# Gate integers of the quantised feed-forward stage: from VectorE to GpSimd

## The chip, the cores and the metric

The kernel runs as one program on all 8 NeuronCores of one Trainium2 chip. Each core has its own sequencers for TensorE (PE; its weight loads are listed apart as PEld), VectorE (DVE), ScalarE (ACT), GpSimd (POOL) and SyncE (SP, which here issues DMAs). The engines share the on-chip memory SBUF and meet only at semaphores. The metric is the time of one execution on the device in microseconds, on the slowest core; of several runs the median is given.

## The reference

Two layers, each an attention over a context and then a feed-forward part, on 32 sequences of 100 rows of 256 numbers. The change lies in the first feed-forward part alone, which quantises every intermediate result with one scale for the whole tensor:

```python
def act_qdq(x):
    qmax = 2.0 ** (ACT_BITS - 1) - 1.0            # 16 bits
    scale = jnp.maximum(jnp.max(jnp.abs(x)) / qmax, 1e-12)
    return jnp.clip(jnp.round(x / scale), -qmax - 1.0, qmax) * scale

x = act_qdq(x)
up = act_qdq(x @ lpbq_dequant(w_up).T)
gate = act_qdq(x @ lpbq_dequant(w_gate).T)
sig = fixed_qdq_u16(jax.nn.sigmoid(gate))
gate = act_qdq(gate * sig)
o = act_qdq(gate * up)
return o @ lpbq_dequant(w_down).T
```

A scale needs the greatest magnitude of a whole tensor, so each `act_qdq` parts the work into a part before the maximum is known and a part after it. Every core computes the gate and up parts for all 32 sequences, so that no core needs another's maximum; the last product, by `w_down`, is then done for its own four sequences alone.

## The kernel before

`stage_ffn` is written engine by engine: each engine has one list of instructions in a fixed order, and semaphores, counted up by the producers, are all that holds it back. There is no scheduler. The 3200 rows are taken in NG = 8 groups (t) of 400 columns; features lie on the 128 partitions, in FC = 6 tiles.

First TensorE makes the gate product for all groups, and ScalarE brings it to SBUF (`gate`). VectorE takes the maxima, computes the gate's scale and signals `gate_scaled`. Then the stretch begins that this text is about. TensorE makes the up product, and beside it the gate is worked on in CH = 16 chunks k of 128 x 1200 numbers, two for each group. For one chunk these steps follow each other:

- the gate's integers `gi` (int16): gate times `inv`, rounded by the conversion. Chunks 0, 1, 4, 8 and 12 are made by ScalarE (line 1237), the others by VectorE (line 1333, in `integers_of_gate`)
- from chunk 2 on, the magnitudes' integers `ga`, by ScalarE (line 1239)
- the sigmoid of `gi`, written over the chunk's place in `gate`, by ScalarE (line 1242)
- the sigmoid's integers `sq` (uint16), by VectorE (line 1340)
- the product of `gi` (or `ga`) and `sq`, back into `gate`, with its greatest value, by VectorE (line 1325; lines 1320 and 1322 for chunks 0 and 1)

Between the chunks ScalarE brings the up product out of PSUM (line 1227, three instructions for a group, two tiles each), and VectorE takes each group's maximum of it (line 1314, `maxima`). On VectorE, group t is: two chunks (`gated`), then `maxima(1, t)`. In ScalarE's list a sigmoid stands behind the first and the second `out` of a group.

`gi` lies in a ring of RING = 3 places: two are in the tile `t_w_gate`, one in `t_w_up`. A place is free once the sigmoid and the product of the chunk three before have read it (`sg_ready`, `gs_ready`). `gated(k)` calls `integers_of_gate(k + 1)` first, so VectorE makes a chunk's integers one chunk ahead. The call `halves` gives both operands an outermost dimension of two.

GpSimd has two instructions in this stage, the high and low part of `w_down` (lines 1413, 1415), once TensorE is done with the gate weights. SyncE waits for the second one (`down_low`) before it loads the next stage's operands.

When the last product is done, VectorE takes the maxima of all statistics (lines 1377, 1378), goes once over TensorE to spread them over the partitions, and computes the next scales. Only then does the next part of the stage start.

Of the kernel before, what the change touches and what calls it, by code (L numbers as in the profile page):

```python
# [18 lines left out]
ALU = mybir.AluOpType  # L19
# [43 lines left out]
def wait_from_one(eng, semaphore, value):  # L63

    if value > 0:
        eng.wait_ge(semaphore, value)
# [1048 lines left out]
def stage_ffn(nc, ap, dram, keep, ffw, w_gate, xnT, up, split, gate, o_own, sc, late, early, early_loaded):  # L1115
# [3 lines left out]
    with ExitStack() as ctx:  # L1119
# [12 lines left out]
        CH = PER * NG  # L1132
        chunk = lambda y, k: y[:, R * (k % PER):R * (k % PER) + R, cols(k // PER)]

        halves = lambda t: t.rearrange("p c (h n) -> p h c n", h=2)
# [5 lines left out]
        RING = 3  # L1141
        gi, ga, sq = places[:RING], places[RING + 1:2 * RING + 1], [places[n].bitcast(U16) for n in (RING, 2 * RING + 1)]

        def spent(k, half):

            if k < 2:
                return places[2 * half + k]
            words = gate[:, :, :].bitcast(I16)
            first = 2 * GT * ((k - 2) // PER) + half * GT
            return words[:, R * (k % PER):R * (k % PER) + R, first:first + GT]  # L1150

        go, uo = [[spent(k, half) for k in range(CH)] for half in range(2)]
        loaded = [sem(f"loaded{t}") for t in range(NG)]
        down_high, down_low = sem("down_high"), sem("down_low")
        BANKS = 6
        spread_mm = sem("spread_mm")
        (part_max, all_max, chain, scaled, rounded, xi_ready, x_high, xq_ready, mm, out_ready, maxed,
         w_high, w_low, gate_scaled, gi_act, gi_dve, sg_ready, sq_ready, ga_ready, gs_ready, gs_max, both_scaled, go_ready,
         uo_act, uo_dve, o_ready, o_max) = [sem(n) for n in (
             "part_max", "all_max", "chain", "scaled", "rounded", "xi", "x_high", "xq", "mm", "out",  # L1160
             "maxed", "w_high", "w_low", "gate_scaled", "gi_act", "gi_dve", "sg", "sq", "ga", "gs", "gs_max", "both_scaled", "go",
             "uo_act", "uo_dve", "o", "o_max")]
        M = 2 * FC
        FIRST = FC * NG
# [4 lines left out]
        gi_by_act = lambda k: k < PER or k % 4 == 0  # L1169
        gi_by = lambda act, k: sum(gi_by_act(n) == act for n in range(k + 1))  # L1170

        with nc.Block() as block:
            @block.sync
            def _(sp):
                for t in range(NG - 1):
                    sp.dma_start(x(t), dram["xn1T"][:, :, G * t:G * (t + 1), :].rearrange("c p b n -> p c (b n)"))\
                        .then_inc(loaded[t], 16)

                sp.wait_ge(rounded, G)
                sp.dma_start(early["wf"], ap["wf"].rearrange("(c p) n -> p c n", p=128)).then_inc(early_loaded["wf"], 16)  # L1180
                sp.wait_ge(down_low, 1)
                sp.dma_start(early["x1"], dram["x1"].rearrange("b n d -> n b d")).then_inc(early_loaded["x1"], 16)
                sp.dma_start(early["wq"], ap["wq1"].rearrange("(c p) n -> p c n", p=128)).then_inc(early_loaded["wq"], 16)
                sp.wait_ge(mm, 2 * FIRST)
                for first, n, width in BIAS_ROWS:
                    sp.dma_start(early["bias"][first:first + n, :, 0:width], shifted_line(dram["line"], first, n, width))\
                        .then_inc(early_loaded["bias"], 16)
# [28 lines left out]
            @block.scalar  # L1216
            def _(act):
                def high(t):
                    act.wait_ge(xi_ready, t + 1)
                    nc.scalar.copy(xq(group(0, t), 0), x(group(0, t))).then_inc(x_high, 1)  # L1220

                def out(phase, t, m):

                    j = FIRST * phase + FC * t + m

                    act.wait_ge(mm, FIRST + FC * (t + 1) if phase and m else j + 2)
                    nc.scalar.activation((gate, up)[phase][:, m:m + 2, cols(group(phase, t))], P_[:, j % BANKS:j % BANKS + 2, 0:GT],  # L1227
                                         ACT.Abs if phase and t else ACT.Copy, scale=sc["scale"][:, 0:1]).then_inc(out_ready, 1)

                def sigmoid(k):  # L1230
                    u = k % RING
                    if k == 0:
                        act.wait_ge(gate_scaled, 1)

                    wait_from_one(act, gs_ready, k - RING + 1)
                    if gi_by_act(k):
                        nc.scalar.activation(gi[u], chunk(gate, k), ACT.Copy, scale=sc["inv"][:, 1:2]).then_inc(gi_act, 1)
                    if k >= PER:
                        nc.scalar.activation(ga[u], chunk(gate, k), ACT.Abs, scale=sc["inv"][:, 1:2]).then_inc(ga_ready, 1)
                        act.wait_ge(ga_ready, k - PER + 1)  # L1240
                    act.wait_ge(gi_act if gi_by_act(k) else gi_dve, gi_by(gi_by_act(k), k))
                    nc.scalar.activation(chunk(gate, k), gi[u], ACT.Sigmoid, scale=sc["scale"][:, 1:2]).then_inc(sg_ready, 1)

                high(0)
                high(1)
                for t in range(NG):
                    for m in range(0, FC - 2, 2):
                        out(0, t, m)
                    if t + 2 < NG:
                        high(t + 2)  # L1250
                    out(0, t, FC - 2)
                    if t == 1:
                        nc.scalar.copy(w_up[0][:, :], ffw["w_up"][:, :]).then_inc(w_high, 1)
                    if t == 2:
                        nc.scalar.activation(sc["part"][:, 4:5], keep["neg_half"][:, 0:1], ACT.Sigmoid)
                for t in range(NG):
                    for j in range(FC // 2):
                        out(1, t, 2 * j)
                        if t > 0 and j < PER:
                            sigmoid(PER * (t - 1) + j)  # L1260
                for j in range(PER):
                    sigmoid(PER * (NG - 1) + j)
                act.wait_ge(both_scaled, 1)
                for k in range(CH):

                    wait_from_one(act, go_ready, k - 1)
                    nc.scalar.activation(go[k], chunk(gate, k), ACT.Copy, scale=sc["inv"][:, 3:4]).then_inc(go_ready, 1)
                    if turn(k) == BY_ACT:
                        nc.scalar.activation(uo[k], chunk(up, k), ACT.Copy, scale=sc["inv"][:, 2:3]).then_inc(uo_act, 1)

            @block.vector
            def _(dve):
# [52 lines left out]
                        dve.tensor_tensor_reduce(own, sizes, right, 1.0, 0.0, ALU.mult, ALU.max,  # L1325
                                                 sc["stat2"][:, k:k + 1]).then_inc(ready, 1)

                def integers_of_gate(k):
                    if k < CH and not gi_by_act(k):

                        wait_from_one(dve, sg_ready, k - RING + 1)
                        wait_from_one(dve, gs_ready, k - RING + 1)
                        dve.tensor_scalar(halves(gi[k % RING]), halves(chunk(gate, k)), sc["inv"][:, 1:2], None, ALU.mult).then_inc(gi_dve, 1)

                def gated(k):
                    u = k % RING
                    integers_of_gate(k + 1)
                    dve.wait_ge(sg_ready, k + 1)
                    wait_from_one(dve, gs_ready, k - 1)
                    dve.tensor_scalar(halves(sq[k % 2]), halves(chunk(gate, k)), 65536.0, 65535.0, ALU.mult, ALU.min).then_inc(sq_ready, 1)  # L1340
                    if k >= PER:
                        dve.wait_ge(ga_ready, k - PER + 1)
                    dve.wait_ge(sq_ready, k + 1)
                    product(k, gi[u], sq[k % 2], ga[u], chunk(gate, k), gs_ready, gs_max)
# [27 lines left out]
                for j in range(PER):  # L1372
                    gated(PER * (NG - 1) + j)
# [36 lines left out]
            @block.gpsimd  # L1410
            def _(pool):
                pool.wait_ge(mm, FIRST)
                pool.tensor_copy(w_gate[0][:, :], ffw["w_down"][:, :]).then_inc(down_high, 1)
                pool.wait_ge(down_high, 1)
                pool.tensor_tensor(w_gate[1][:, :], ffw["w_down"][:, :], w_gate[0][:, :], ALU.subtract)\
                    .then_inc(down_low, 1)


def stage_own(nc, ap, out, dram, keep, ffw, w_down, o_own, sc, early, early_loaded, stored):
# [545 lines left out]
def program(nc, ap, out):  # L1965
# [9 lines left out]
    with ExitStack() as ctx:  # L1975
# [4 lines left out]
        with ExitStack() as ffn:  # L1980
# [38 lines left out]
            with nc.sbuf_tensor("up", [128, FC, B * T], F32) as up, nc.sbuf_tensor("gate", [128, FC, B * T], F32) as gate:  # L2019
                stage_ffn(nc, ap, dram, keep, ffw, w_gate, xnT, up, split, gate, o_own, sc, late, early, early_loaded)  # L2020
# [58 lines left out]
```

## Time and profile before

| | us |
|---|---|
| median of 3 runs | 638.76 (637.15 to 641.18) |
| the profiled execution's own time | 639.59 |
| its span on the slowest core, core 6 | 637.5 |
| spans of the eight cores | 630.9 to 637.5 |
| busy: TensorE / VectorE / ScalarE / GpSimd | 489.8 / 461.3 / 413.2 / 179.8 |

The span is the time from the first to the last instruction of a core, and the rest of the execution's time lies around it. Busy times are means over stages that have different limits; what a change in one stretch is worth is to be read from that stretch. All times in the rows below are microseconds from the span's start on core 6. VectorE's instructions overlap a little at their ends, so the cost of one is best read from its start to the next one's start.

### The profile page before, as it was taken

What the parts mean: (1) busy time and instruction counts of PE and PEld (TensorE: products, weight loads), DVE (VectorE), ACT (ScalarE), POOL (GpSimd) and SP (SyncE); (2) the same over time, 40 slices, a digit from 0 to 9 for tenths busy, and PEclk for the clock granted to TensorE, in tenths of its full rate; (3) what the DMA queues carried; (4) which work ended last, traced back from release to release, by engine and by line L of the source; (5) the groups of instructions that cost most, each with busy time, mean ns of one, the idle gap of its engine ahead of it and who ended that gap; (6) DMA issues with size and microseconds to landing.
All of it is one profiled execution on the core that took longest, in us unless ns stands there. A gap on an engine that the chain in (4) does not pass through costs nothing. (4 is left out here: it accounts for less than half of the span.)

```text
span 637.5 us, 13357 instructions; the slowest of 8 cores (630.9 to 637.5 us)
## 1 busy us (share of the span) xinstructions
PE 489.8 (77%) x4835; PEld 420.3 (66%) x4835; DVE 461.3 (72%) x1047; ACT 413.2 (65%) x715; POOL 179.8 (28%) x227
## 2 busy tenths in 40 slices
PE   3748999989999999889991999998820027688884
PEld 3635887778888888777760999997710027356662
DVE  4635588998888887657664586499998975577972
ACT  4224677677887878776651475489985964277561
POOL 2313215768577766312221000300000002150000
PEclk9786899999999999999996899999985559558997
DMA  5898768767576657641735400100033025576000
GB/s 154 161 200 162 174 148 200 200 163 158 144 162 147 159 125 154 144 79 52 134 63 113 145 0 1 35 8 1 1 80 94 0 45 111 95 126 139 8 9 13
DMA packets 48108, 65.42 MB, mean 103 GB/s; under 512 B 15494, under 2 KB 44523, under 8 KB 46091
## 3 DMA queue, kind: packets, MB, share of 16 engines
q1 hardware_dynamic: 46555, 63.29, 45.9%
q10 hardware_dynamic: 1488, 1.29, 0.7%
q8 instruction: 39, 0.64, 0.5%
q14 instruction: 26, 0.21, 0.1%
HBM read 46.57 MB, written 17.95 MB: 101 GB/s over the span
## 5 line engine op out<-in xcount | busy, mean ns | idle before, releaser
L933 DVE TENSOR_REDUCE b_S<-b_S 100x8 f32<-100x800 f32 x64 | 63.6, 994 | 28.5 <-PE b_S L548 28.5
L745 ACT CAST b_qs<-b_ST 16x400 bf16<-16x400 f32 x128 | 56.0, 483 | 40.5 <-PE b_ST L575 39.8
L754 ACT ACTIVATE b_p<-b_ST 100x400 f32<-100x400 f32 x128 | 57.3, 500 | 7.3 <-PE b_ST L548 6.5
L73 PE MATMUL c_P<-up,late 128*128 128x400 f32 x288 | 54.8, 347 | 6.6 <-ACT up L1227 6.6
L73 PEld LDWEIGHTS c_P<-up,late 128*128 128x128 f32 x288 | 51.8, 188 | 9.4 <-ACT up L1227 9.3
L73 PE MATMUL c_P<-up,w_gate_high 128*128 128x400 f32 x192 | 52.3, 354 | 4.4 <-DVE up L1309 4.4
L1091 POOL TENSOR_TENSOR b_rstd<-b_ve,neg_half 100x1 f32<-100x1 f32 x32 | 17.9, 558 | 112.4 <-DVE b_ve L994 112.4
L545 PE MATMUL b_S<-b_pad_rhs,ones_ident 101*100 101x400 bf16 x128 | 44.5, 348 | 5.3 <-issue 5.3
L548 PEld LDWEIGHTS b_S<-b_ks,b_qs 96*100 96x100 bf16 x512 | 44.0, 131 | 6.5
L548 PEld LDWEIGHTS b_ST<-b_qs,b_ks 112*100 112x100 bf16 x512 | 43.0, 128 | 6.2
L548 PE MATMUL b_S<-b_ks,b_qs 96*100 96x100 bf16 x512 | 46.1, 214 | 0.0
L548 PE MATMUL b_ST<-b_qs,b_ks 112*100 112x100 bf16 x512 | 45.3, 211 | 0.0
L545 PE MATMUL b_ST<-causal_rhs,b_pad_lhs 101*100 101x400 bf16 x128 | 43.7, 342 | 0.5 <-ACT b_qs L745 0.5
L78 PE MATMUL c_P<-ident,part 128*128 128x128 f32 x5 | 1.9, 422 | 54.2 <-DVE part L1402 32.8
L1851 DVE CUSTOM_DVE_ANT_0 h_biased<-h_S,late 100x361 f32<-100x361 f32 x64 | 32.3, 527 | 14.5 <-PE h_S L1582 13.5
L73 PEld LDWEIGHTS c_P<-up,w_gate_high 128*128 128x128 f32 x192 | 37.0, 196 | 4.7 <-DVE up L1309 4.6
L1944 POOL TENSOR_TENSOR h_rstd<-h_ve,neg_half 100x1 f32<-100x1 f32 x4 | 2.6, 647 | 126.1 <-DVE h_ve L109 126.1
L78 PEld LDWEIGHTS c_P<-ident,part 128*128 128x128 f32 x5 | 0.8, 181 | 55.3 <-DVE part L1402 33.2
L1227 ACT ACTIVATE gate<-c_P,scale 128x800 f32<-128x800 f32 x24 | 22.3, 928 | 22.8 <-PE c_P L73 22.8
L73 PE MATMUL c_P<-up,w_gate_low 128*128 128x400 f32 x96 | 34.0, 354 | 0.0
L597 PE MATMUL b_O<-b_p,b_va 100*17 100x100 f32 x1024 | 28.9, 254 | 0.0
L1779 ACT ACTIVATE h_p<-h_p 121x600 f32<-121x600 f32 x24 | 16.9, 704 | 18.0 <-DVE h_p L1870 17.9
(330 smaller groups left out, 1573.7 us busy)
## 6 DMA issues: line engine op xcount, KB each, us to landing
b_qs<-scratch_q SPq DMA_DIRECT2D x16, 400.0 KB, 7.7
scratch_k<-b_kp SPq DMA_DIRECT2D x8, 600.0 KB, 5.5
b_ks<-scratch_k SPq DMA_DIRECT2D x8, 600.0 KB, 7.2
scratch_q<-b_qp SPq DMA_DIRECT2D x7, 600.0 KB, 3.7
b_ks<-scratch_k SPq DMA_DIRECT2D x8, 400.0 KB, 8.8
b_qs<-scratch_q SPq DMA_DIRECT2D x16, 200.0 KB, 5.1
scratch_xn1T<-xnT SPq DMA_DIRECT2D x28, 100.0 KB
up<-scratch_xn1T SPq DMA_DIRECT2D x7, 400.0 KB, 7.3
```

The source lines that it names most:

```text
L73: last = nc.tensor.matmul(out, left[a](c), right[b](c), start=(n == 0), stop=(n == len(terms) - 1))
L78: return nc.tensor.matmul(out, in_, ident, start=True, stop=True, is_transpose=True)
L545: nc.tensor.matmul(out[0:T, 0:4 * T], lhs, rhs[:, :, :].rearrange("p a n -> p (a n)"), start=True, stop=False, skip_group_check=True)
L548: last = nc.tensor.matmul(out[0:T, j * T:(j + 1) * T], left(heads + j), right(heads + j), start=False, stop=True, skip_group_check=True)
L597: last = nc.tensor.matmul(OP[r:r + DV, g * T:(g + 1) * T], va[t // G % VSLOTS][0:T, t % G, head, :], p[2 * h + j // QUARTER][:, j % QUARTE ...
L745: nc.scalar.copy(qs[t // G % 2][STACK:ROWS, HALF * h + 4 * b:HALF * h + 4 * b + 4, t % G * T:(t % G + 1) * T], ST[(4 * t + 2 * h) % len(ST ...
L754: nc.scalar.activation(p[r][:, :, :].rearrange("p j n -> p (j n)"), ST[n % len(ST)][0:T, 0:4 * T], ACT.Exp).then_inc(p_ready, 1)
L933: dve.tensor_reduce(top.rearrange("p (a j) -> p a j", a=2), SC[:, :, 0:4 * T].rearrange("p a (j n) -> p a j n", n=T), AX_X, ALU.max)\
L1091: pool.tensor_tensor(rstd[:, :], ve[:, :], keep["neg_half"][0:T, 0:1], ALU.pow).then_inc(pow1, 1)
L1227: nc.scalar.activation((gate, up)[phase][:, m:m + 2, cols(group(phase, t))], P_[:, j % BANKS:j % BANKS + 2, 0:GT], ACT.Abs if phase and t ...
L1779: nc.scalar.activation(p[i % NP][:, :, :], p[i % NP][:, :, :], ACT.Exp).then_inc(p_ready, 1)
L1851: dve.tensor_tensor_reduce(biased[j % 2][:, :], SC[j % 2][:, 0:S], bias[0:T, HALF * h + j, 0:S], 1.0, -3.0e38, ALU.add, ALU.max, top[h][:, ...
```

## The change

GpSimd makes the gate integers that VectorE made: chunks 2, 3, 5, 6, 7, 9, 10, 11, 13, 14 and 15. Its list has them in one loop behind its two instructions on `w_down`, with the same two waits for the ring's place, and a wait for its own instruction before. `integers_of_gate` and its call are gone from VectorE; ScalarE waits for the semaphore `gi_pool` in place of `gi_dve`. GpSimd's form takes the chunk as it lies, without `halves`.

```diff
-                    act.wait_ge(gi_act if gi_by_act(k) else gi_dve, gi_by(gi_by_act(k), k))
+                    act.wait_ge(gi_act if gi_by_act(k) else gi_pool, gi_by(gi_by_act(k), k))
...
-                def integers_of_gate(k):
-                    if k < CH and not gi_by_act(k):
-
-                        wait_from_one(dve, sg_ready, k - RING + 1)
-                        wait_from_one(dve, gs_ready, k - RING + 1)
-                        dve.tensor_scalar(halves(gi[k % RING]), halves(chunk(gate, k)), sc["inv"][:, 1:2], None, ALU.mult).then_inc(gi_dve, 1)
-
                 def gated(k):
                     u = k % RING
-                    integers_of_gate(k + 1)
                     dve.wait_ge(sg_ready, k + 1)
...
                 pool.tensor_tensor(w_gate[1][:, :], ffw["w_down"][:, :], w_gate[0][:, :], ALU.subtract)\
                     .then_inc(down_low, 1)
+                pool.wait_ge(down_low, 1)
+                pool.wait_ge(gate_scaled, 1)
+                for k in range(CH):
+                    if not gi_by_act(k):
+                        wait_from_one(pool, sg_ready, k - RING + 1)
+                        wait_from_one(pool, gs_ready, k - RING + 1)
+                        wait_from_one(pool, gi_pool, gi_by(False, k) - 1)
+                        pool.tensor_scalar(gi[k % RING], chunk(gate, k), sc["inv"][:, 1:2], None, ALU.mult).then_inc(gi_pool, 1)
```

On VectorE, the third group of the stretch (chunks 2 and 3 between two maxima), before (-) and after (+). A row has the line, the operation, what it writes and reads, and the size; line numbers behind the removed function fall by eight, and line 1332 is line 1340 of before:

```order
 L1314 TENSOR_REDUCE stat<-up 128x1
-L1333 TENSOR_SCALAR t_w_gate<-gate,inv 128x2x3x200
-L1340 TENSOR_SCALAR t_w_up<-gate 128x2x3x200
+L1332 TENSOR_SCALAR t_w_up<-gate 128x2x3x200
 L1325 ISA gate,stat<-o_own,t_w_up 128x3x400
 L1325 ISA stat 128x1
-L1340 TENSOR_SCALAR o_own<-gate 128x2x3x200
+L1332 TENSOR_SCALAR o_own<-gate 128x2x3x200
 L1325 ISA gate,stat<-o_own 128x3x400
 L1325 ISA stat 128x1
 L1314 TENSOR_REDUCE stat<-up 128x1
```

The gate integers between the maximum and the sigmoid's integers are gone; the rest keeps its order. In all of the stretch VectorE loses eleven rows like that one.

On GpSimd, the whole of its list in this stage after the change:

```order
+L1405 CAST w_gate_high<-t_w_down 128x1536
+L1407 TENSOR_TENSOR w_gate_low<-t_w_down,w_gate_high 128x1536
+L1416 TENSOR_SCALAR t_w_up<-gate,inv 128x1200
+L1416 TENSOR_SCALAR t_w_gate<-gate,inv 128x1200
+L1416 TENSOR_SCALAR t_w_up<-gate,inv 128x1200
+L1416 TENSOR_SCALAR t_w_gate<-gate,inv 128x1200 x4
+L1416 TENSOR_SCALAR t_w_up<-gate,inv 128x1200
+L1416 TENSOR_SCALAR t_w_gate<-gate,inv 128x1200
+L1416 TENSOR_SCALAR t_w_up<-gate,inv 128x1200
+L1416 TENSOR_SCALAR t_w_gate<-gate,inv 128x1200
```

The first two rows are the old ones; behind them stand eleven multiplications by `inv`, in the chunks' order. The other engines' lists are unchanged.

## Rows read from the trace of the kernel before

**Rows 1.** Busy time by stretch: length, then each engine's us (x instructions), granted clock, DMA.
```profile
445.00:460.00 15.00, 12.41 (x66) 11.42 (x65) 14.42 (x17) 14.59 (x15) 0.00 (x0) 1.00 0.00 1
```

**Rows 2.** Waits from 414 to 487: engine, tile, line <- releaser: total, times, longest.
```profile
ACT gate L1242 <- DVE t_w_gate L1333: 3.2, 3, 1.9
ACT gate L1242 <- DVE t_w_up L1333: 0.3, 1, 0.3
```

**Rows 3.** Timeline of VectorE: start, us, line, operation, out<-in, xcount [idle before <-releaser].
```profile
418.76 1.41 DVE L1320 TENSOR_TENSOR gate<-t_w_gate,t_w_up 128x1200 f32<-128x1200 int16 x1
...
422.27 0.78 DVE L1340 TENSOR_SCALAR o_own<-gate 128x1200 uint16<-128x1200 f32 x1
...
425.85 2.64 DVE L1314 TENSOR_REDUCE stat<-up 128x1 f32<-128x2400 f32 x1
428.41 0.83 DVE L1333 TENSOR_SCALAR t_w_gate<-gate,inv 128x1200 int16<-128x1200 f32 x1
429.16 0.78 DVE L1340 TENSOR_SCALAR t_w_up<-gate 128x1200 uint16<-128x1200 f32 x1
430.09 1.41 DVE L1325 CUSTOM_DVE_ANT_0 gate<-o_own,t_w_up 128x1200 f32<-128x1200 int16 x1 [0.15 <-DVE t_w_up L1340]
431.42 0.08 DVE L1325 DVE_READ_ACCUMULATOR2_ANT stat<- 128x1 f32 x1
...
482.93 0.08 DVE L1325 DVE_READ_ACCUMULATOR2_ANT stat<- 128x1 f32 x1
```

**Rows 4.** Timeline of ScalarE: the sigmoids of chunks 13 and 15.
```profile
470.83 1.30 ACT L1242 ACTIVATE gate<-t_w_gate,scale 128x1200 f32<-128x1200 int16 x1
...
478.59 1.30 ACT L1242 ACTIVATE gate<-t_w_gate,scale 128x1200 f32<-128x1200 int16 x1 [1.95 <-DVE t_w_gate L1333]
```

**Rows 5.** Groups of GpSimd by line and form: xcount | busy us, mean ns | idle before.
```profile
L139 POOL TENSOR_SCALAR q_w_gate<-q_w_gate 128x384 f32<-128x384 f32 x4 | 6.1, 1514 | 0.1
L1415 POOL TENSOR_TENSOR w_gate_low<-t_w_down,w_gate_high 128x1536 fp32r<-128x1536 f32 x1 | 3.5, 3515 | 0.1
L1047 POOL TENSOR_SCALAR b_off<-b_off 100x4 f32<-100x4 f32 x8 | 1.9, 243 | 0.7
L1413 POOL CAST w_gate_high<-t_w_down 128x1536 fp32r<-128x1536 f32 x1 | 1.5, 1472 | 65.8 <-PE c_P L73 65.8
```

**Rows 6.** Timelines of both engines near 559; two lines' durations, ns min/median/max.
```profile
558.76 1.47 DVE L1935 TENSOR_TENSOR h_bias_low<-late,h_bias_high 121x600 fp32r<-121x600 f32 x2
558.88 2.61 POOL L1489 CAST h_ks<-select 16x1444 bf16<-16x1444 f32 x1
560.60 0.90 DVE L1862 SCALAR_TENSOR_TENSOR h_minus<-h_top,h_minus 100x8 bf16<-100x8 f32 x1
...
L1862 DVE SCALAR_TENSOR_TENSOR h_minus<-h_top,h_minus x8: 163/164/897, 549.8 to 609.9; 100x8 bf16<-100x8 f32 x8
L1489 POOL CAST h_ks<-select x6: 1384/1388/2606, 557.4 to 565.9; 16x1444 bf16<-16x1444 f32 x6
```

**Rows 7.** Timelines of VectorE and GpSimd near 17, and an earlier instruction of line 837.
```profile
9.59 0.69 DVE L837 SCALAR_TENSOR_TENSOR wq_low<-q_w_down,wq_high 128x512 fp32r<-128x512 f32 x1
...
16.45 0.99 DVE L842 TENSOR_TENSOR b_kp<-b_krest,b_kp 128x800 bf16<-128x800 f32 x1
16.45 1.38 POOL L1057 COPY b_pad_rhs<-causal_rows 100x400 bf16<-100x400 bf16 x1
17.36 1.01 DVE L837 SCALAR_TENSOR_TENSOR wv_low<-q_w_down,wv_high 128x512 fp32r<-128x512 f32 x1
```

**Rows 8.** Timelines of VectorE and GpSimd near 135, and line 120 at 100.
```profile
100.60 0.19 DVE L120 TENSOR_SCALAR scale_w_gate<-scale_w_gate 128x48 f32<-128x48 f32 x1
...
133.90 1.74 DVE L118 TENSOR_REDUCE scale_w_down<-q_w_down 128x48 f32<-128x1536 f32 x1
134.31 1.71 POOL L1063 TENSOR_TENSOR b_qp<-b_qrest,b_qp 128x800 bf16<-128x800 f32 x1
135.67 0.38 DVE L120 TENSOR_SCALAR scale_w_down<-scale_w_down 128x48 f32<-128x48 f32 x1
```

More of the change, by code:

```diff
@@ L1157, in stage_ffn @@
         (part_max, all_max, chain, scaled, rounded, xi_ready, x_high, xq_ready, mm, out_ready, maxed,
-         w_high, w_low, gate_scaled, gi_act, gi_dve, sg_ready, sq_ready, ga_ready, gs_ready, gs_max, both_scaled, go_ready,
+         w_high, w_low, gate_scaled, gi_act, gi_pool, sg_ready, sq_ready, ga_ready, gs_ready, gs_max, both_scaled, go_ready,
          uo_act, uo_dve, o_ready, o_max) = [sem(n) for n in (
              "part_max", "all_max", "chain", "scaled", "rounded", "xi", "x_high", "xq", "mm", "out",
-             "maxed", "w_high", "w_low", "gate_scaled", "gi_act", "gi_dve", "sg", "sq", "ga", "gs", "gs_max", "both_scaled", "go",
+             "maxed", "w_high", "w_low", "gate_scaled", "gi_act", "gi_pool", "sg", "sq", "ga", "gs", "gs_max", "both_scaled", "go",
              "uo_act", "uo_dve", "o", "o_max")]
```

## The prediction, made before the result was known

> **What bounds the stage now.** I read the views from the stage inward. The table of stretches comes first: from 445 to 460 us VectorE is busy 14.42 of 15 us and ScalarE 14.59, while GpSimd does nothing [rows 1]. So two engines are full there, and freeing one of them alone can give only what the other one leaves. The list of waits says how much that is: ScalarE's sigmoids waited for VectorE's integers 3.2 us in three waits and 0.3 us in a fourth [rows 2]. TensorE waits for ScalarE in this stretch and does not set its length.
>
> The timeline of VectorE gives the unit of time [rows 3]. By start-to-start distances, a maximum of the up product takes 2.56 us (425.85 to 428.41), a chunk of gate integers 0.75, the sigmoid's integers (line 1340) 0.93 with the wait behind them, and a product 1.33. From the second maximum at 425.85 to the last product's end at 483.01 are 57.16 us. The sum fits: 7 maxima of 2.56, 14 chunks of 0.93 + 1.33 and 10 gate integers of 0.75 make 17.9 + 31.6 + 7.5 = 57.1. Here VectorE simply runs from one instruction to the next; this walk is what ends the stage, since the statistics after it need the last product.
>
> **What the change removes.** Eleven gate integers leave VectorE, not ten: chunks 2, 3, 5, 6, 7, 9, 10, 11, 13, 14 and 15. Chunk 2's stood ahead of 425.85, and what follows it there waited for the sigmoid of chunk 1 anyway, so it is worth nothing. The other ten are worth 10 x 0.75 = 7.5 us of VectorE's walk. Could the stage take all of it? No: with no cost on GpSimd the end is set by ScalarE. The waits before the sigmoid of chunk 13 (3.5 less the 1.95 us one before the last sigmoid [rows 2, 4]) are 1.6 us. That sigmoid would end at 472.13 - 1.6 = 470.5, and behind it stand a chunk (2.26), a maximum (2.56) and two chunks (4.52) of VectorE: the end is 479.9. So the whole change can give at most **3.1 us**, 0.5% of the run. A gain of more than 1% is out of reach.
>
> **What it adds: price of one instruction.** GpSimd gets eleven multiplications of 1200 f32 elements by a per-partition scalar, to int16. No row shows that form there. The nearest is the same operation on the same engine: 384 elements with two arithmetic steps take 1.51 us [rows 5]; a tiny one takes 0.24 [rows 5], so an element costs 3.3 ns. The upper bound keeps that rate although one step falls away: 1200 x 3.3 ns + 0.24 = **4.2 us**. The lower bound is a plain copy on GpSimd, 1.47 us for 1536 elements [rows 5], so 1.15 us for 1200, or **1.3** with a scalar to fetch. Between them: if a copy's share is 0.96 ns an element, each arithmetic step costs (3.3 - 0.96) / 2 = 1.2 ns, and one step makes 2.1 ns, 2.8 us in all. The two-input subtraction on GpSimd scales to the same: 3.52 us x 1200 / 1536 = 2.75 [rows 5]. I take **2.75 us**.
>
> The Trainium skill (GPSIMD Engine Reference, section 4.1, Engine selection) calls one-input elementwise work on GpSimd roughly line-rate; by that the instruction would be near the lower bound and the change about -1.4 us, as rival C has it. The 3.3 ns per element of the two-step row speak against it for this operation, which is why I do not take it.
>
> **Room in the ring.** Chunk k's integers may start when product k - 3 has freed the slot, and the sigmoid of k comes three chunks of some 4.1 us behind that one. Eleven instructions of 2.75 us are 30 us in a stage of 70. By itself, then, GpSimd is early enough, even at 4.2 us. Nothing else is queued behind its waits in this stage: its two older instructions (lines 1413 and 1415) stay ahead, so SyncE's loads are released as before, and the next stage's first GpSimd work comes much later.
>
> **What it costs VectorE.** GpSimd and VectorE stand in each other's way, and rows show it in both directions. At 558.88 a GpSimd cast took 2.61 us where it otherwise takes 1.39, because two VectorE subtractions with both inputs in SBUF were running [rows 6]. In return a VectorE instruction of 0.16 us, issued at 560.60, took 0.90: it ended at 561.50, so it did its own work from 561.33, 0.15 us before the cast's end at 561.49 [rows 6]. So a GpSimd instruction keeps VectorE out for its length less 0.15 us. A VectorE operation with one SBUF input waits too, when it runs at two elements a cycle: 48 elements took 0.38 us instead of 0.19 behind a GpSimd instruction [rows 8]. A reduction does not: the same GpSimd instruction ran its 1.71 us undisturbed beside the VectorE reduction that started at 133.90 [rows 8].
>
> So maxima (line 1314) are free cover, and line 1340 and the products (line 1325) are not. Now the order on both engines. For even k the slot comes free with an odd product, and a maximum follows: GpSimd runs under 2.56 us of cover, and the next VectorE instruction waits max(0, d - 0.15 - 2.45), d being the price of one; at 2.75 that is 0.15, three times (chunks 6, 10, 14). For odd k the slot comes free with an even product, and the other sigmoid's integers follow at once on VectorE. GpSimd's request arrives while they run, gets in when they end, and the odd product, which starts 0.14 us behind them, waits d - 0.15 - 0.14 = 2.46 us. That happens for chunks 5, 7, 9, 11, 13, 15: six products. That GpSimd gets in between two VectorE instructions is seen at 16.45: its copy, issued with VectorE's 0.99 us subtraction, ended at 17.83, and the next VectorE instruction took 1.01 us instead of 0.69 [rows 7].
>
> Chunk 3's integers start at about 420.3, when product 0 has ended (418.76 + 1.41), and hold off line 1340 of chunk 1, which stood at 422.27 [rows 3], until 422.9: 0.6 us later (d - 2.1).
>
> **Sum.** -7.5 + 6 x 2.46 + 3 x 0.15 + 0.6 = **+8.3 us**. ScalarE does not add to it: VectorE's walk becomes the longer one by then, and ScalarE waits. The profiled execution took 639.59 us, 0.83 above the median of the runs; it would become 647.9, and the median **647.1**.
>
> **Rivals.**
> - **A, the forecast** (one instruction between 2 and 3.3 us, products blocked): +2.7 to +14. The sign turns at d = 1.54, where six waits eat the 7.5 us; 1% (6.4 us, about what a measurement of this kernel tells from no change) is passed at d = 2.53. Chance 0.42.
> - **B, the two-step rate holds**: d = 4.2 gives -7.5 + 6 x 3.91 + 3 x 1.6 + 2.1 = +22.9, so 661.7. For it: it is the only rate that rows show for this operation. Against: one arithmetic step fewer. Chance 0.25.
> - **C, not slower**: GpSimd runs near its copy rate, d = 1.3, and the six waits shrink to 1.0 us each: -7.5 + 6.1 = -1.4, so 637.4; with no blocking at all -3.1, so 635.7. It decides below d = 1.54. For it: the cast row at 0.96 ns an element. Against: the two-step row. Chance 0.20.
> - **D, VectorE keeps the way**: GpSimd does not get in between line 1340 and its product, as its cast at 558.88 did not get in between two subtractions that followed each other without a gap [rows 6]. Then odd chunks too slip under the next maximum; in three of them two instructions must share one (5.5 - 0.15 - 2.56 = 2.8 us over): -7.5 + 3 x 2.8 + 0.1 = +1.0, so 639.8. Against it: here VectorE is idle 0.15 us between the two [rows 3]. Chance 0.13.
>
> **Numbers.** The time of A is 647.1. The range goes from 636 (most of C) to 662 (B), which leaves out some 2 in 10. Faster by over 1%: 0.02, as only something not seen here could do it. Slower by over 1%: all of B and about two thirds of A, 0.53. Within 1%: 0.45, made of C, D and the lower part of A.
>
> **What would show it.** In the new profile, line 1416 has GpSimd's duration; subtract the waits by taking its shortest. Line 1325 should show six products of about 3.9 us instead of 1.41 (recorded either as a longer product or as idle time before it), at chunks 3, 5, 7, 9, 11, 13, and the maxima should keep 2.65. From the second maximum to the last product should be 64.8 us instead of 57.2. If the shortest of line 1416 is under 1.6, C is right; if it is near 4.2, B is. If the products stay at 1.41 with GpSimd instructions lying under maxima, it is D. If ScalarE's sigmoids wait long for line 1416 while VectorE's products stay short, my account of the ring was wrong.

## The result and the profile after

The changed kernel takes 649.76 us (median of 5 runs, 648.08 to 651.14) where the kernel before, run beside it, takes 637.92 us. The ratio is 1.0174 [1.015, 1.0199]: **11.8 us slower**. The profiled execution took 651.14 us. Some executions run in a slower state with a lower granted clock; the ratios, here and below, compare only the others, with those of the kernel before run beside them, and give a 95% interval in brackets.

I compare the two traces by one stretch of this stage, since nothing outside it changed: from the small VectorE instruction that writes `unit` (line 1355 now) to the end of the last product's accumulator read. It is 72.20 us before and 83.92 us after (medians over the eight cores; after, all lie between 83.91 and 83.94). The difference of 11.72 us is all of the loss but a tenth of a microsecond. I call this length "the stretch" in all that follows.

The timeline of VectorE in the changed kernel, core 2 (start, duration, engine, line, operation, tiles; in brackets the idle time before and what ended it). Line 1332 makes the sigmoid's integers, 1325 is the product, 1314 a maximum:

```profile
423.04 2.03 DVE L1332 TENSOR_SCALAR o_own<-gate 128x1200 uint16<-128x1200 f32 x1 [0.65 <-ACT gate L1242]
...
427.87 2.64 DVE L1314 TENSOR_REDUCE stat<-up 128x1 f32<-128x2400 f32 x1
430.43 0.78 DVE L1332 TENSOR_SCALAR t_w_up<-gate 128x1200 uint16<-128x1200 f32 x1
431.36 1.41 DVE L1325 CUSTOM_DVE_ANT_0 gate<-o_own,t_w_up 128x1200 f32<-128x1200 int16 x1 [0.16 <-DVE t_w_up L1332]
...
432.70 0.78 DVE L1332 TENSOR_SCALAR o_own<-gate 128x1200 uint16<-128x1200 f32 x1
433.62 3.99 DVE L1325 CUSTOM_DVE_ANT_0 gate<-o_own 128x1200 f32<-128x1200 int16 x1
...
437.54 2.64 DVE L1314 TENSOR_REDUCE stat<-up 128x1 f32<-128x2400 f32 x1
440.10 1.63 DVE L1332 TENSOR_SCALAR t_w_up<-gate 128x1200 uint16<-128x1200 f32 x1
```

And GpSimd's instructions of the same time:

```profile
421.11 3.32 POOL L1416 TENSOR_SCALAR t_w_gate<-gate,inv 128x1200 int16<-128x1200 f32 x1 [5.75 <-DVE gate L1320]
432.94 3.73 POOL L1416 TENSOR_SCALAR t_w_up<-gate,inv 128x1200 int16<-128x1200 f32 x1 [8.51 <-DVE stat L1325]
437.77 3.32 POOL L1416 TENSOR_SCALAR t_w_gate<-gate,inv 128x1200 int16<-128x1200 f32 x1 [1.11 <-DVE stat L1325]
```

Read the two lists side by side. The gate integers of 0.83 us that stood behind the maxima and elsewhere [rows 3] are gone. In their place other VectorE instructions have grown, and each of them lies over a GpSimd instruction:

- The product of chunk 2 at 431.36 takes its usual 1.41 us. The product of chunk 3 at 433.62 takes 3.99: a wait of 2.58 recorded as length. GpSimd's instruction was issued at 432.94 while line 1332 ran, and ended at 436.67. It took 0.41 longer than its shortest; if all of that lay ahead, it began its own 3.32 us at 433.35. The product ended at 437.61, so, reckoned in the same way, it did its own work from 436.20.
- The maximum at 437.54 keeps its 2.64 us beside the GpSimd instruction of 437.77. Line 1332 behind it takes 1.63 instead of 0.78.
- Line 1332 of chunk 1, at 423.04, takes 2.03: it stood under the GpSimd instruction of 421.11, and lost 1.25.

The groups of the two lines show how often (the form with `o_own` alone is the seven odd chunks' products, whose two operands both lie in that tile; the three numbers are the shortest, middle and longest in ns):

```profile
L1416 POOL TENSOR_SCALAR t_w_gate<-gate,inv x7: 3318/3723/3729, 421.1 to 483.8; 128x1200 int16<-128x1200 f32 x7
L1325 DVE CUSTOM_DVE_ANT_0 gate<-o_own x7: 1408/3986/3987, 433.6 to 494.1; 128x1200 f32<-128x1200 int16 x7
```

Six of these products waited. The sum of what was lost: 6 x 2.58 = 15.5 (products), 3 x 0.85 = 2.55 (line 1332 behind a maximum), 1.25 (line 1332 of chunk 1), less the 7.5 that left VectorE: **+11.8 us**, against 11.72 measured.

The busy shares don't show this. The table of stretches (busy time and instructions of TensorE, its weight load, VectorE, ScalarE and GpSimd, then the granted clock, the DMA share and GB/s):

```profile
445.00:460.00 15.00, 10.58 (x50) 9.91 (x49) 14.71 (x10) 11.68 (x12) 7.97 (x3) 0.89 0.00 1
```

VectorE counts as busy for 14.71 of 15 us, even more than before [rows 1], but it gets 10 instructions done where it got 17 before; a good part of that time is waiting. ScalarE fell from 14.59 to 11.68. The waits in the stage, us in total, times and longest:

```profile
ACT gate L1242 <- POOL t_w_gate L1416: 7.0, 4, 2.6
...
ACT gate L1242 <- POOL t_w_up L1416: 3.8, 2, 2.6
```

ScalarE's sigmoids now wait 10.8 us for GpSimd, where 3.2 us in three waits and a fourth of 0.3 stood before [rows 2]. That invites a second story, which the experiments had to separate from the first.

### The profile page after: what moved, and what is told of

It reads as the page before. It is cut to its first block and busy times, and to the rows that moved or that the text cites. A ratio compares the mean times of both kernels' runs of the same rounds, so it can differ in the third digit from the quotient of the medians.

```text
span 649.2 us, 13358 instructions; the slowest of 8 cores (642.4 to 649.2 us)
## 1 busy us (share of the span) xinstructions
PE 493.3 (76%) x4835; PEld 424.0 (65%) x4835; DVE 472.8 (73%) x1036; ACT 413.5 (64%) x715; POOL 217.9 (34%) x238
## 5 line engine op out<-in xcount | busy, mean ns | idle before, releaser
L73 PE MATMUL c_P<-up,late 128*128 128x400 f32 x288 | 57.4, 359 | 10.0 <-ACT up L1227 10.0
L73 PEld LDWEIGHTS c_P<-up,late 128*128 128x128 f32 x288 | 54.7, 198 | 12.4 <-ACT up L1227 12.3
L1851 DVE CUSTOM_DVE_ANT_0 h_biased<-h_S,late 100x361 f32<-100x361 f32 x64 | 32.3, 528 | 13.9 <-PE h_S L1582 12.6
L1227 ACT ACTIVATE gate<-c_P,scale 128x800 f32<-128x800 f32 x24 | 22.3, 928 | 22.9 <-PE c_P L73 22.9
L1416 POOL TENSOR_SCALAR t_w_gate<-gate,inv 128x1200 int16<-128x1200 f32 x7 | 24.9, 3552 | 24.5 <-DVE stat L1325 16.4
L1314 DVE TENSOR_REDUCE stat<-gate 128x1 f32<-128x2400 f32 x8 | 21.2, 2652 | 9.5 <-ACT gate L1227 9.5
```

Source lines behind the costliest of these rows:

```text
L73: last = nc.tensor.matmul(out, left[a](c), right[b](c), start=(n == 0), stop=(n == len(terms) - 1))
L1314: dve.tensor_reduce(sc["stat"][:, phase, t:t + 1], (gate, up)[phase][:, :, cols(group(phase, t))], mybir.AxisListType.XY, ALU.max, apply_a ...
L1416: pool.tensor_scalar(gi[k % RING], chunk(gate, k), sc["inv"][:, 1:2], None, ALU.mult).then_inc(gi_pool, 1)
L1851: dve.tensor_tensor_reduce(biased[j % 2][:, :], SC[j % 2][:, 0:S], bias[0:T, HALF * h + j, 0:S], 1.0, -3.0e38, ALU.add, ALU.max, top[h][:, ...
```

## The experiments

**Theory 1** (the prediction's): GpSimd's instruction keeps VectorE's line 1332 and products out while it runs, and VectorE's walk sets the end. **Theory 2**: GpSimd is simply too slow or too late for the ring of three, so ScalarE waits and everything behind it; the long products go with it and are not its cause. **Theory 3**: the loss comes from the dependence on GpSimd's data, not from its running.

### Only chunks whose slot comes free ahead of a maximum

In e1 and e2 VectorE keeps its `integers_of_gate` for the chunks that are not in the list.

```diff
+        ON_POOL = (2, 6, 10, 14)
+        gi_sem = lambda k: gi_act if gi_by_act(k) else gi_pool if k in ON_POOL else gi_dve
...
-                    if not gi_by_act(k):
+                    if k in ON_POOL:
```

> GpSimd makes only the even chunks 2, 6, 10 and 14; VectorE makes the seven odd ones as before the change. Theory 1 (GpSimd's instructions keep VectorE's line 1332 and its products waiting, and that alone costs the time): an even chunk starts with a maximum and costs VectorE 0.85 us where it ends past it, against 0.75 us of integers saved, so 3 x 0.85 - 3 x 0.75 = +0.3 us against the kernel before (range -1.5 to +2), and no product of about 4 us. Theory 2 (GpSimd is simply too slow and late, and ScalarE's sigmoids wait for it, whichever chunk it makes): the cost goes by the number of chunks, 4/11 of 11.8 = +4.3 us.

Measured: the stretch is 72.30 us, +0.10 against before; the time's ratio is 1.0025 [0.9986, 1.0063]. The products are all short:

```profile
L1327 DVE CUSTOM_DVE_ANT_0 gate<-o_own x7: 1408/1409/1411, 431.4 to 480.7; 128x1200 f32<-128x1200 int16 x7
```

On balance four of the eleven moved instructions cost nothing, as theory 1 says. They lie under maxima, and the VectorE instruction behind three of these waits 0.8 us, about what each of them takes off VectorE. Here that is VectorE's own gate integers, which come first behind the maximum.

### Only the odd chunks

```diff
+        ON_POOL = (3, 5, 7, 9, 11, 13, 15)
```

> GpSimd makes only the odd chunks 3, 5, 7, 9, 11, 13 and 15; VectorE makes the four even ones. Theory 1: six products wait 2.58 us, line 1332 of chunk 1 waits 1.25 us, seven times 0.75 us are saved: 15.5 + 1.25 - 5.25 = +11.5 us against the kernel before (range 9 to 13), nearly the whole cost of the change. Theory 2: 7/11 of 11.8 = +7.5 us.

Measured: 84.12 us, +11.92; ratio 1.019 [1.0141, 1.0238]. The whole loss is in these seven, and the products show it:

```profile
L1327 DVE CUSTOM_DVE_ANT_0 gate<-o_own x7: 1408/3902/3984, 435.6 to 495.6; 128x1200 f32<-128x1200 int16 x7
```

The stretch is 0.2 us longer than with the whole change. Chunk 2's integers, which VectorE keeps, wait here for GpSimd: 2.83 us at 423.57 instead of 0.83, and this 2.0 stands where theory 1 put 1.25 for line 1332. Theory 2 had +7.5 here.

### The odd chunks, one product later

The same seven chunks, with a wait for one product more, so that GpSimd starts together with a maximum. It starts more than 2 us later, so theory 2 has to make it worse.

```diff
-                        wait_from_one(pool, gs_ready, k - RING + 1)
+                        wait_from_one(pool, gs_ready, k - 1)
```

> As the run with the odd chunks alone, but each GpSimd instruction also waits for the product of the chunk two before (not three before), an odd one, so that it starts together with a maximum. Same work on GpSimd, started later. Theory 1: no product waits; seven times line 1332 behind a maximum waits 0.85 us, seven times 0.75 us are saved: +0.7 us against the kernel before (range -1 to +3). Theory 2: GpSimd is later still, so it is slower than the run with the odd chunks, +11.5 us or more.

Measured: 72.06 us, -0.14 against before and -12.06 against e2; ratio 0.998 [0.9957, 1.0002]. A wait more on GpSimd took away the whole loss. The timeline of both engines on core 5 at one chunk:

```profile
429.13 2.65 DVE L1316 TENSOR_REDUCE stat<-up 128x1 f32<-128x2400 f32 x1
429.36 3.32 POOL L1426 TENSOR_SCALAR t_w_up<-gate,inv 128x1200 int16<-128x1200 f32 x1 [5.12 <-DVE stat L1327]
...
431.69 1.63 DVE L1342 TENSOR_SCALAR t_w_up<-gate 128x1200 uint16<-128x1200 f32 x1
433.47 1.41 DVE L1327 CUSTOM_DVE_ANT_0 gate<-o_own,t_w_up 128x1200 f32<-128x1200 int16 x1
```

And the group of products, shortest, middle and longest in ns:

```profile
L1327 DVE CUSTOM_DVE_ANT_0 gate<-o_own x7: 1408/1408/1410, 427.8 to 477.6; 128x1200 f32<-128x1200 int16 x7
```

GpSimd's 3.32 us run beside the maximum and hold line 1342 behind it by 0.85 us; the products keep 1.41. Theory 2 falls. Six such holds of 0.85 make 5.1 us, and the seven integers of 0.75 that left VectorE are worth 5.25: the difference is the -0.14 measured.

### GpSimd's work without its data being needed

The kernel before, in which VectorE still makes all its integers, plus eleven GpSimd multiplications of the same form and size at the same points into a tile of their own. Nobody reads the tile and nobody waits for it.

```diff
+        spare = ctx.enter_context(nc.sbuf_tensor("spare", [128, N], I16))
...
+                    wait_from_one(pool, sg_ready, k - RING + 1)
+                    wait_from_one(pool, gs_ready, k - RING + 1)
+                    wait_from_one(pool, idle_work, n)
+                    pool.tensor_scalar(spare[:, :], w_gate[0][:, 0:N].bitcast(F32), sc["inv"][:, 1:2], None, ALU.mult).then_inc(idle_work, 1)
```

> The kernel before, with VectorE making its eleven chunks of integers as ever; GpSimd in addition makes eleven multiplications of the same form and size at the points of the change (same waits), from an operand and into a tile of 1200 int16 that nothing else uses. No engine waits for them. Theory 1 (the shared way to SBUF): VectorE is kept waiting as in the change and saves nothing; six waits of about 2.6 us, three of 0.85 and one of 1.25 make +16 to +19 us of the stage against the kernel before. Theory 3 (VectorE's long products come from data or ring places that GpSimd holds): nothing depends on GpSimd here, so within 1 us of the kernel before.

Measured: 91.69 us, +19.5; ratio 1.0307 [1.0257, 1.0357]. GpSimd's and VectorE's timelines:

```profile
437.50 3.73 POOL L1424 TENSOR_SCALAR spare<-w_gate_high,inv 128x1200 int16<-128x1200 f32 x1 [9.93 <-DVE stat L1326]
...
438.19 3.99 DVE L1326 CUSTOM_DVE_ANT_0 gate<-o_own 128x1200 f32<-128x1200 int16 x1
```

```profile
425.44 2.76 DVE L1334 TENSOR_SCALAR t_w_up<-gate,inv 128x1200 int16<-128x1200 f32 x1
```

The product waits the same 2.58 us for an instruction that has nothing to do with it: other input, other output, and no semaphore of GpSimd's that VectorE waits for. Theory 3 falls. So semaphores are not all that holds VectorE back here: GpSimd's running does it without one. The loss is 0.5 us more than the upper figure of what was expected. The terms named there add up to 19.3 already. Beyond them, chunk 2's gate integers (line 1334, the second fence) are held by 1.93 us, where line 1341 behind them was expected to be held by 1.25; other holds are some hundredths shorter.

### The same places, a short GpSimd instruction

If GpSimd's running is the price, a shorter instruction at the same place must pay less. A copy to int16 stands in for the multiplication, so the scaling of these eleven chunks is left out.

```diff
-                        pool.tensor_scalar(gi[k % RING], chunk(gate, k), sc["inv"][:, 1:2], None, ALU.mult).then_inc(gi_pool, 1)
+                        pool.tensor_copy(gi[k % RING], chunk(gate, k)).then_inc(gi_pool, 1)
```

> The change as it is, with a plain copy to int16 on GpSimd in place of the multiplication by the scale (the scaling of eleven chunks is left out). By the copy row a copy of 1200 elements takes 1.15 to 1.3 us. Theory 1: the six products wait about 0.7 to 0.9 us each, nothing ends past a maximum: 6 x 0.8 - 7.5 = -2.7 us against the kernel before, with -3.1 as the limit that ScalarE sets (range -3.5 to -1). Theory 2 says the same sign, but ScalarE's waits for GpSimd, 10.7 us in the changed kernel, must be gone. If neither holds and blocking is not a matter of GpSimd's duration, the time stays near the changed kernel's, +8 to +12 us.

Measured: 70.16 us, -2.03; ratio 0.9931 [0.9892, 0.9969]. The groups:

```profile
L1416 POOL CAST t_w_gate<-gate x7: 1187/1188/1622, 416.9 to 467.1; 128x1200 int16<-128x1200 f32 x7
...
L1325 DVE CUSTOM_DVE_ANT_0 gate<-o_own x7: 1408/2158/2161, 428.2 to 476.2; 128x1200 f32<-128x1200 int16 x7
```

Four of the products wait 0.75 us instead of 2.58; at the other two places line 1332 comes late behind its sigmoid and is held instead, by 0.9 us (1.66 at 451.16, 1.68 at 467.29). The change turns from a loss into a small gain. So rival C of the prediction described a real kernel, only with another instruction than the one the change has.

### The work divided

GpSimd makes chunk 2 whole and two thirds (800 of 1200 elements) of seven other chunks, one under each maximum; VectorE makes the rest of these, and chunks 5, 9 and 13 whole.

```diff
+        WHOLE, SPLIT = (2,), (3, 6, 7, 10, 11, 14, 15)
...
+                        wait_from_one(pool, gs_ready, k - RING + 1 + k % 2)
+                        pool.tensor_scalar(gi[k % RING][:, 0:b, :], chunk(gate, k)[:, 0:b, :], sc["inv"][:, 1:2], None, ALU.mult).then_inc(gi_pool, 1)
```

> One GpSimd instruction for each maximum, cut to two of a chunk's three tiles (800 of 1200 elements): chunks 3, 6, 7, 10, 11, 14 and 15, the odd ones after the product of the chunk two before; VectorE makes the third tile and all of chunks 5, 9 and 13; GpSimd makes all of chunk 2. Theory 1: 800 elements take 0.24 + 800 x 2.57 ns = 2.3 us and end under the maximum (2.56), so nothing waits; the third tile costs VectorE about 0.34 us: -7.5 + 3 x 0.75 + 7 x 0.34 = -2.9 us of the stage, with -3.1 as ScalarE's limit (range -3.1 to -1.5; ratio 0.995 to 0.998). Theory 2 (GpSimd too late): ScalarE waits for it, 0 to +4 us.

Measured: 70.15 us, -2.05; ratio 0.997 [0.9946, 0.9993]. The timeline of both engines, and the group of products:

```profile
430.04 2.65 DVE L1320 TENSOR_REDUCE stat<-up 128x1 f32<-128x2400 f32 x1
...
430.28 2.28 POOL L1431 TENSOR_SCALAR t_w_gate<-gate,inv 128x800 int16<-128x800 f32 x1 [6.57 <-DVE stat L1331]
```

```profile
L1331 DVE CUSTOM_DVE_ANT_0 gate<-o_own x7: 1408/1409/1410, 428.7 to 476.3; 128x1200 f32<-128x1200 int16 x7
```

With the slow form, 2.28 us from 430.28 end at 432.56, inside the maximum that ends at 432.69, and no product waits. It is a gain of a few tenths of a per cent.

### What makes the multiplication slow

The prediction's main unknown was the price of one instruction. Extra GpSimd multiplications, put where it has nothing else to do while the gate product is made, try one feature at a time: a scalar from a tile (`one`) or a constant, int16 or f32 as the output, one step or two.

```diff
+                    for to, n, first, second in ((short, N, one, None), (short, N, 0.5, None), (wide, N, one, None), (wide, N, 0.5, None),
+                                                 (wide, N, 0.5, 0.5), (short, N, one, 0.5), (short, N // 2, one, None)):
...
+                        pool.tensor_scalar(to[:, 0:n], word[:, 0:n], first, second, ALU.mult, *(() if second is None else (ALU.add,))).then_inc(forms, 1)
```

> The changed kernel, with 21 extra multiplications on GpSimd while it is idle in the gate product: seven forms, three times each, into memory that is not used yet. Their shortest durations give the price by form. In the change, 1200 f32 to int16 by a per-partition scalar took 3.32 us, where I had put 2.75. If the scalar from memory is what I missed, the immediate makes it 2.8; if the conversion to int16 is, the f32 output makes it 2.8; if a second arithmetic step costs what I took (1.2 ns an element), two steps to f32 take 4.2 and one step 2.8; 600 elements should take about 1.8. If one step and two steps take the same, the two-step row was the right one to go by.

Measured, GpSimd's timeline on core 3, in order: constant to int16; constant to f32; two steps to f32; two steps with the tile's scalar to int16; one step with the tile's scalar to int16 (the other rows left out). VectorE works beside them, so a form's duration varies by some tenths, and the shortest is its price:

```profile
352.08 3.53 POOL L1413 TENSOR_SCALAR o_own<-t_w_down 128x1200 int16<-128x1200 f32 x1
...
359.31 3.44 POOL L1413 TENSOR_SCALAR o_own<-t_w_down 128x1200 f32<-128x1200 f32 x1
362.84 1.49 POOL L1413 TENSOR_SCALAR o_own<-t_w_down 128x1200 f32<-128x1200 f32 x1
364.43 1.46 POOL L1413 TENSOR_SCALAR o_own<-t_w_down,inv 128x1200 int16<-128x1200 f32 x1
...
368.05 3.37 POOL L1413 TENSOR_SCALAR o_own<-t_w_down,inv 128x1200 int16<-128x1200 f32 x1
```

Neither the scalar nor the conversion costs more than that spread. A second step makes the instruction **cheaper**, 1.46 instead of 3.37 us. That is against every reading I had of the two-step row [rows 5]. The next kernel tried pairs of operations in the same place, all f32 with constants:

```diff
+                    for op, then, n in ((ALU.add, ALU.subtract, 384), (ALU.mult, ALU.add, 384), (ALU.mult, ALU.add, N), (ALU.add, ALU.mult, N),
+                                                 (ALU.mult, ALU.mult, N), (ALU.mult, ALU.subtract, N), (ALU.add, None, N)):
```

> The changed kernel with 21 extra GpSimd instructions in its idle time, seven forms with immediates from f32 to f32, three times each, to see which pairs of steps are the fast ones: add and subtract at 384 elements (the form of line 139, 1.51 us there), multiply and add at 384, and at 1200 elements multiply and add, add and multiply, multiply and multiply, multiply and subtract, and a single add. If the pair multiply and add alone is fast, add and subtract at 384 takes 1.5 and multiply and add about 0.5 us, and the other pairs at 1200 stay at about 4; if any second step makes it fast, line 139's 1.5 us stays unexplained.

Measured, GpSimd on core 6, in order: multiply and subtract; a single add; add and subtract on 384 elements; multiply and add on 384; multiply and add on 1200:

```profile
355.31 4.49 POOL L1413 TENSOR_SCALAR o_own<-t_w_down 128x1200 f32<-128x1200 f32 x1
359.88 3.46 POOL L1413 TENSOR_SCALAR o_own<-t_w_down 128x1200 f32<-128x1200 f32 x1
363.43 1.81 POOL L1413 TENSOR_SCALAR o_own<-t_w_down 128x384 f32<-128x384 f32 x1
365.32 0.52 POOL L1413 TENSOR_SCALAR o_own<-t_w_down 128x384 f32<-128x384 f32 x1
365.91 1.20 POOL L1413 TENSOR_SCALAR o_own<-t_w_down 128x1200 f32<-128x1200 f32 x1
```

Add then multiply and multiply twice took 1.20 and 1.19 us at their shortest. So the pairs made of multiply and add alone run at about 1 ns an element; a single operation, or a pair with a subtraction, at about 3 to 5. These extra instructions hold VectorE too, so the times of the two kernels, 666.88 and 661.15 us in one run each, say nothing of the change. The row from which I took a rate [rows 5] is an add with a subtraction, one of the slow pairs.

### The multiplication with a neutral addition

The changed kernel with "times the scale, plus 0" in place of "times the scale".

```diff
-                        pool.tensor_scalar(gi[k % RING], chunk(gate, k), sc["inv"][:, 1:2], None, ALU.mult).then_inc(gi_pool, 1)
+                        pool.tensor_scalar(gi[k % RING], chunk(gate, k), sc["inv"][:, 1:2], 0.0, ALU.mult, ALU.add).then_inc(gi_pool, 1)
```

> The change with one alteration: GpSimd's multiplication gets a second arithmetic step, an addition of 0.0, which leaves the result as it is. In the run with seven forms 1200 elements with that second step took 1.46 us against 3.37 without. Theory 1: nothing ends past a maximum, and the six products wait 0.7 to 1.0 us each: 6 x 0.85 - 7.5 = -2.4 us of the stage against the kernel before (range -3.1, ScalarE's limit, to -1.3), so 14 us less than the change. If the shorter duration were only how the profile draws it, the time would stay the changed kernel's (+11.7 us).

Measured: 70.02 us, -2.18; ratio 0.9943 [0.991, 0.9976].

```profile
L1416 POOL TENSOR_SCALAR t_w_gate<-gate,inv x7: 1267/1672/1900, 417.7 to 468.0; 128x1200 int16<-128x1200 f32 x7
...
L1325 DVE CUSTOM_DVE_ANT_0 gate<-o_own x7: 1409/2242/2247, 429.0 to 476.8; 128x1200 f32<-128x1200 int16 x7
```

```profile
436.19 1.67 POOL L1416 TENSOR_SCALAR t_w_gate<-gate,inv 128x1200 int16<-128x1200 f32 x1 [3.55 <-DVE stat L1325]
...
436.87 2.25 DVE L1325 CUSTOM_DVE_ANT_0 gate<-o_own 128x1200 f32<-128x1200 int16 x1
```

A second operation on one line is worth 83.92 - 70.02 = 13.9 us, so the shorter duration is real and not only how the profile draws it. The blocking is still there (products of 2.24), only short.

### Short, and under the maxima

To that, e9 adds the later wait for odd chunks; e10 also gives GpSimd chunks 4, 8 and 12, which ScalarE made.

```diff
-                        wait_from_one(pool, gs_ready, k - RING + 1)
+                        wait_from_one(pool, gs_ready, k - RING + 1 + k % 2)
```

> As the run with the second step, and the odd chunks also wait for the product of the chunk two before, so that they start with a maximum. Theory 1: no product waits; in three maxima two instructions of 1.46 us share 2.56 us and line 1332 waits some 0.5 us: VectorE's walk is 7.5 - 1.5 = 6.0 us shorter, so ScalarE's limit decides: -3.1 us of the stage (range -3.1 to -2.3). The ring has less lead here; if GpSimd is then late for the sigmoids, ScalarE waits for line 1416, and it is 0 to +3 us.

Measured: 69.28 us, -2.92; ratio 0.9959 [0.9927, 0.9991]. The products are all 1.41 again (first fence). In the list of waits line 1332 now waits for ScalarE's sigmoid 3.5 us in six waits (second fence), where it waited 0.9 us in two in e8:

```profile
L1325 DVE CUSTOM_DVE_ANT_0 gate<-o_own x7: 1408/1409/1410, 432.5 to 479.6; 128x1200 f32<-128x1200 int16 x7
```

```profile
DVE o_own L1332 <- ACT gate L1242: 3.5, 6, 1.0
```

That is the limit of 3.1 us that the prediction worked out for ScalarE, reached within 0.2; ScalarE is busy 14.87 us of the 15 from 445 to 460, and its sigmoids wait for nobody. So ScalarE has to be relieved next:

```diff
-        gi_by_act = lambda k: k < PER or k % 4 == 0
+        gi_by_act = lambda k: k < PER
```

> As the run before this one, and GpSimd also makes chunks 4, 8 and 12 for ScalarE. That takes 3 x 1.19 = 3.6 us from ScalarE, whose limit becomes -6.7 us; two GpSimd instructions then share each of six maxima: 6 x 0.5 - 7.5 = -4.5 us of the stage on VectorE's side. Theory 1: -4.5 us (range -6 to -3.2), ratio about 0.993. If ScalarE does not set the limit that the run before this one meets, it is no faster than that one.

Measured: 66.25 us, -5.95; 631.94 us (median) beside 639.41 for the kernel before; ratio **0.9888 [0.9848, 0.9929]**, which is 4.5 to 9.7 us and holds the 5.95. It is faster than the kernel before, and so than the changed one. VectorE and GpSimd around one maximum, and the table of a stretch of 15 us:

```profile
431.76 2.65 DVE L1314 TENSOR_REDUCE stat<-up 128x1 f32<-128x2400 f32 x1
...
432.00 1.27 POOL L1416 TENSOR_SCALAR t_w_up<-gate,inv 128x1200 int16<-128x1200 f32 x1 [5.79 <-DVE stat L1325]
433.46 1.27 POOL L1416 TENSOR_SCALAR t_w_gate<-gate,inv 128x1200 int16<-128x1200 f32 x1 [0.19 <-POOL t_w_up L1416]
...
434.33 1.04 DVE L1332 TENSOR_SCALAR t_w_up<-gate 128x1200 uint16<-128x1200 f32 x1
```

```profile
425.00:440.00 15.00, 13.74 (x74) 13.07 (x73) 14.41 (x15) 14.87 (x15) 4.40 (x4) 1.00 0.01 1
```

Two GpSimd instructions share a maximum and hold line 1332 by only 0.26 us, where 0.5 had been expected. Over the stretch the holds make 1.6 us (four of 0.26 and one of 0.55), and 1.6 - 7.5 = -5.9. VectorE gets 15 instructions done in these 15 us, and 15 again from 445 to 460, where the changed kernel got 10; ScalarE is full.

## Why the prediction was right, and where its size was off

- **The sign and the mechanism** held: GpSimd gets in between line 1332 and the odd product, six products wait, line 1332 waits three times behind a maximum and once at chunk 1. The range held the time. e1, e2 and e3 show that place is what counts, and e7 that it is GpSimd's running and not its data.
- **What was removed**, 10 x 0.75 = 7.5, stands: with it the terms add up to 11.8 against 11.72.
- **The price of one instruction, 2.75 us, is the step that failed.** It measured 3.32, just past the 2 to 3.3 that the prediction set for its forecast. I took the two-step row as the upper bound, and thought one step fewer to be cheaper, between that row and the copy. The runs show that the number of steps doesn't set the price: the same multiplication costs 1.27 with an addition behind it (e8) and 3.32 alone. That the estimate fell only 17% short is luck, since its working has the wrong form: it lets a second step cost 1.2 ns an element, and the second step of e8 saves 2.05 us in all. The Trainium skill (GPSIMD Engine Reference, section 4.1, Engine selection) calls one-input elementwise work on GpSimd roughly line-rate; the copy (1.19 us for 1200 elements) and the multiplication with an addition behave so here, the single multiplication does not, and the measurement decides.
- **The hold on a product**, forecast as d - 0.29, measured 2.58 = d - 0.74. Two pieces were missing, 0.13 and 0.32. By the reckoning above GpSimd began 0.13 us before line 1332's end (433.35 against 433.48), not at it. And the product came in 0.47 us before GpSimd's end (436.20 against 436.67), where I had taken 0.15 from one row [rows 6]. In e8, with the short form, it is 0.15 again (GpSimd ended at 436.19 + 1.67 = 437.86, the product's own work began at 436.87 + 2.25 - 1.41 = 437.71). With 3.32 and my formulas the sum would have been -7.5 + 6 x 3.03 + 3 x 0.72 + 1.22 = +14.1; the shorter hold takes back 6 x 0.45 = 2.7. So two errors of opposite sign stand in the forecast of +8.3: too low a price and too long a hold.
- **Line 1332 behind a maximum**: 0.85 three times, not 0.15; the formula gives 0.72 at the true price, and the other 0.13 is that GpSimd starts 0.23 us after the maximum (437.77 against 437.54), where 0.11 was allowed for. **Chunk 1**: 1.25, not 0.6; formula 1.22. Both come in the main from the price.
- The sum of these steps went from +8.3 to +11.8, and the walk from the second maximum to the last product from the 64.8 us foretold to 67.65.
- **Rival B** (+22.9) had the price too high and the hold too long. **Rival D** fell: GpSimd did get in. **ScalarE's waits** of 10.8 us were foretold to be without effect, and e3 shows that a later GpSimd doesn't hurt; e9 shows the limit that ScalarE sets, 2.92 us measured against 3.1, once VectorE runs free.

## What to carry to other kernels

An engine's busy share can hide that it stands still: compare the shortest and the middle duration of one form, and look for what the other engine runs at that moment. In this kernel VectorE's products and conversions paid for work given to GpSimd wherever the two overlapped, and its reductions did not; so it is worth trying to put such work under reductions, if need be with a later wait. And price an instruction by a row of the very form, operations included, before moving eleven of it.

## What the runs showed of the hardware

- On GpSimd a `tensor_scalar` with multiply and add, in either order, or multiply twice, takes 1.19 to 1.20 us for 1200 f32 elements at its shortest (e11), as a copy does (1.19, e4); a single multiply or add takes 3.32 to 3.5, multiply with subtract 4.47. On 384 elements multiply and add takes 0.51, add with subtract 1.70. Why, no run shows.
- A VectorE product under the single multiplication came in 0.47 us before its end; line 1332 came in 0.14 before it (437.77 + 3.32 = 441.09, and 440.10 + 1.63 - 0.78 = 440.95), and a product under the two-step form 0.15. Why the slow form lets a product in earlier stays open.
- In the changed kernel each of the six GpSimd instructions issued while line 1332 ran got in around the pause of 0.14 us ahead of the product, and kept the way until 0.47 us before its end. Between two VectorE instructions that follow each other without a pause one did not get in: in e2 it was issued at 444.61, while line 1335 ran, had to let line 1342 pass as well, and took 4.39 us.
